# Routing lists from one-hot products, rows fetched block by block, and a rearranged Nystrom stage, in a nine-layer tower

## The chip, the cores and the metric

The kernel runs on one core of one Trainium2 chip. The metric is the device time in microseconds (us) of one execution, from launch to the end of the last core; here one core is all there is. A time of a kernel is the median of several runs. A profile comes from one further execution of its own.

The engines are called as in the profile: PE does matrix products, PEld is its weight loading, DVE the wide vector work, ACT the activations and copies, POOL the slower vector work and the DMAs whose addresses come from data, SP only issues DMAs. Products accumulate in PSUM, eight banks of 128 x 512 floats.

## The reference, cut to what matters

Nine layers run one after the other on 4 images of 256 tokens with 192 features, so on 1024 tokens. Four of them are touched: the Nystrom attention, the two top-2 mixtures of experts (called moe1 and moe3) and the switch layer between them.

```python
# L1 attention: 12 heads of 16, 64 landmarks, Q_lm and K_lm are means over 4 neighbours
kernel1 = softmax(Q @ K_lm.T); kernel2 = softmax(Q_lm @ K_lm.T); kernel3 = softmax(Q_lm @ K.T)
V_inv = K2.T / max(column sums of K2)          # K2 = kernel2
for _ in range(6):
    KV = K2 @ V_inv
    V_inv = 0.25 * V_inv @ (13 I - KV @ (15 I - KV @ (7 I - KV)))
out = (kernel1 @ V_inv @ (kernel3 @ V)) @ w_proj + b_proj + V

# L1 and L3 ffn: 8 experts, two per token
probs = softmax(x @ gate); top_w, top_i = top_k(probs, 2); top_w /= sum(top_w)
out[token] = sum over its two experts e of top_w[e] * (act(x @ w1[e] + b1[e]) @ w2[e] + b2[e])

# L2 ffn: 16 experts, one per token, at most 64 tokens of an image to an expert
routed tokens: x + prob * (relu(n @ wi[e]) @ wo[e]);  others: x + prob * n      # n = normed x
```

## The kernel before, in words

Tokens lie in 8 tiles of 128 partitions. The program is a row of stages (function `stage`); at the end of a stage all engines meet, and the next one begins. Inside a stage every engine has its own written-out program, and semaphores order them. In the PE stages a list `order` names the products, each with the engine ("s" for ACT, "v" for DVE) that takes it out of PSUM; the list gives out the eight banks in turn, so a product waits until the product eight places ahead of it has been taken out.

`nystrom_kernels` computes the three kernels. POOL first clears `max3` and `max1` (L1328, L1329) and then builds `head_ones` and `ident_one`; PE waits for these. PE makes the scores of kernel2 (`k2`) and kernel3 (`k3`, L1359), DVE takes their maxima, and ACT takes the exponentials of `k2` in 24 pieces (L1440). The maxima of `k3` are placed in `max3`, turned by PE (`n3`, L1388) and added to `QL`. DVE takes the maxima of kernel1 (`k1`, `first_max`), divides `kexp` by its sums into `K` (L1505, L1506), and PE turns `K` with a column of sums (`kt`, L1401). Then come the transposed kernels `k3T` and `k1T`, the products of kernel3 with V (`W`, L1415), the column sums of kernel1 (`su`, L1424) and their reciprocals (L1541). `nystrom_invert` runs six rounds in three groups: PE makes products C, E and next (L1593, L1597), DVE subtracts from multiples of the identity (L1623), ACT copies.

A mixture layer has a routing stage (`route_top2` or `switch_route`) and an expert stage (`experts_in_blocks`). Routing takes the logits, a softmax, the best one or two experts as one-hot rows (`pick_first_best`), and counts by two products with a triangle and a full matrix. `Places.find` turns these counts on DVE into a slot for each token and choice; slots come in blocks of 128 that belong to one expert, 23 blocks in all. POOL then scatters every token's row into a list in DRAM, `block_rows`, with one indirect DMA of 128 rows for each tile and choice (L1913): 16 in a top-2 layer, 8 in the switch layer. A row carries in its first column the number of the place to which its result goes back. The list is filled with zeros beforehand, by one DMA in an earlier stage (`reset_rows`, L1903). In moe1 the biases `b2` are added in the routing stage, by products with the gates (L1791, L1796).

The expert stage starts when the scatters have landed: ACT issues five DMAs that read the list into SBUF (L2060), PE turns the rows of two blocks at a time (L2011 to L2013), and for each block makes the hidden rows (L2027, L2032) and the outputs (L2042). The order on PE is turn 0, turn 1, hidden 0, hidden 1, turn 2, outputs 0, and so on. DVE copies the block's w1 out of the resident weights (L2103) and takes the outputs (L2118), POOL scatters them to DRAM (L1990), SP loads w2. At the end `Returned.load` reads the results back with four DMAs (L1928).

Of the kernel before, what the change touches and what calls it, by code (L numbers as in the profile page):

```python
# [24 lines left out]
P = 128  # L25
B, N = 4, 256
T = B * N
# [18 lines left out]
RW = D + 1  # L46
# [75 lines left out]
class Core:  # L122
# [16 lines left out]
    def allocate(self):  # L139
        self.H = self.sb("residual", [P, NT, D])  # L140
        self.XNX = self.sb("normed", [P, NT, RW])
        self.XN = self.XNX[:, :, 1:1 + D]
# [12 lines left out]
        self.zero_row, self.full, self.tri = self.sb("zero_row", [P, RW]), self.sb("full", [P, P]), self.sb("tri", [P, P])  # L155
        self.before = self.sb("before", [P, 16, 16])
        self.multiples, self.slot_number = self.sb("multiples", [P, BLOCKS]), self.sb("slot_number", [P, BLOCKS])
        self.rows_zeroed = self.ctx.enter_context(self.nc.semaphore("rows_zeroed"))
        self.rows_zeroed_at = 0


        names = ["scattered", "returned"] + [f"back{n}" for n in range(4)]
        self.soft = {n: self.ctx.enter_context(self.nc.semaphore(n)) for n in names}
        self.soft_at = {n: 0 for n in names}
        self.block_rows = self.nc.dram_tensor("block_rows", (BLOCKS * P, RW), F32, kind="Internal").ap()
# [163 lines left out]
def tokenizer_patches(c, w):  # L329
# [4 lines left out]
    with ExitStack() as mem:  # L334
        patches = mem.enter_context(nc.sbuf_tensor("patches", [P, STEPS, T], F32))
        convw = mem.enter_context(nc.sbuf_tensor("convw", [P, STEPS, DT], F32))
        with stage(nc, JOB_SEMS + "convw_in0 convw_in1 convw_in2 ident_zero ident_ready tri_full before_full " + PATCH_SEMS
# [344 lines left out]
def constants(c, block, s):  # L682
# [4 lines left out]
    def _(pool):  # L687
        nc.gpsimd.memset(c.zero_row[:, :], 0.0)
# [3 lines left out]
        nc.gpsimd.iota(c.XNX[:, :, 0], pattern=[[2 * P, NT]], base=RETURNS, channel_multiplier=2,  # L692
# [7 lines left out]
        nc.gpsimd.memset(c.ident[:, :], 0.0).then_inc(s["ident_zero"], 1)  # L700

# [8 lines left out]
                                pattern=[[-1, P]], channel_multiplier=1).then_inc(s["ident_ready"], 1)  # L710

# [497 lines left out]
def nystrom_project(c):  # L1209
# [3 lines left out]
    with ExitStack() as mem:  # L1213
        slot_one = mem.enter_context(nc.sbuf_tensor("nys_slot_one", [P, 4], F32))
        one = mem.enter_context(nc.sbuf_tensor("nys_one", [P, 1], F32))
        with stage(nc, JOB_SEMS + "marks_zero marked one_ready v_zero v_cleared") as (block, s):
            jobs = Jobs(c, s, order)
            block.sync(lambda sp: reset_rows(c, sp))
# [70 lines left out]
def nystrom_kernels(c):  # L1289

    nc = c.nc
    with ExitStack() as mem:
# [24 lines left out]
        by_scalar = ("k2", "kt", "k3T", "k1T")  # L1317
        order = [(key, "s" if key[0] in by_scalar else "v") for group in groups for key in group]
        names = JOB_SEMS + "kmax_ready max_zero ones_zero ones_ready k3max_placed k2_ready colsum_took spread_ready dinv_ready"
        with stage(nc, names) as (block, s):  # L1320
# [6 lines left out]
            def _(pool):  # L1327
                nc.gpsimd.memset(max3[:, :, :, :, :], 0.0).then_inc(s["max_zero"], 1)  # L1328
                nc.gpsimd.memset(max1[:, :, :, :, :], 0.0).then_inc(s["max_zero"], 1)  # L1329
# [8 lines left out]
                pool.wait_ge(s["ones_ready"], 5)  # L1338
                pool.wait_ge(s["k2_ready"], 1)
# [4 lines left out]
            def _(pe):  # L1344
                pe.wait_ge(s["ones_ready"], 5)
                for group in groups:
# [37 lines left out]
                    elif kind == "n3":  # L1384
                        hg = group[0][1]
                        pe.wait_ge(s["k3max_placed"], 4)
                        for b in range(B):
                            last[0] = pe.transpose(bank[0][:, b * P:(b + 1) * P], max3[:, b, hg, :, :].rearrange("p r x -> p (r x)"),  # L1388
                                                   c.ident[:, :])
# [19 lines left out]
                    elif kind == "W":  # L1409
                        pe.wait_ge(*jobs.taken(("k3T", HG - 1, 3)))  # L1410
                        for i in range(8):
                            b, p = divmod(8 * group[0][1] + i, PAIRS)
                            for j in range(TPB):
                                tile = TPB * b + j
                                last[0] = pe.matmul(bank[0][:, i * 2 * SLOT:(i + 1) * 2 * SLOT],  # L1415
                                                    k3T[:, tile, 2 * p:2 * p + 2, :].rearrange("p h l -> p (h l)"),
                                                    c.Vslots[:, tile, 2 * p:2 * p + 2, :].rearrange("p h x -> p (h x)"),
                                                    start=(j == 0), stop=(j == TPB - 1))
# [298 lines left out]

def softmax_rows(c, dve, step, s, logits, work, shape):  # L1720

    nc = c.nc
    mx, sm = work
# [19 lines left out]
def route_top2(c, router, gate, slots, block_expert, eps, b2=None, load=None):  # L1743
# [4 lines left out]
    with ExitStack() as mem:  # L1748
# [12 lines left out]
        with stage(nc, JOB_SEMS + "shifted exped picked gates_ready slots_ready second_ready") as (block, s):  # L1761
            jobs = Jobs(c, s, order)
            if load:
                block.sync(load)
# [1287 lines left out]
```

## Time and profile before

| | us |
|---|---|
| median of 3 runs | 1294.96 |
| lowest, highest | 1292.82, 1295.68 |
| profiled execution, its own time | 1292.31 |
| span of that execution, first to last instruction | 1290.6 |
| PE busy, of the span | 1019.9 (79%) |
| DVE, ACT, POOL busy | 526.8, 371.1, 246.4 |
| mean granted clock of PE, share of full | 0.869 |

PE is busy four fifths of the span, but the fifth that is left is not spread evenly: there are stretches where PE stands for ten microseconds and more. The rows below show the stages concerned. Times in them are microseconds from the start of the span.

### The profile page before, as it was taken

What the parts mean: (1) busy time and instruction counts of PE and PEld (TensorE: products, weight loads), DVE (VectorE), ACT (ScalarE), POOL (GpSimd) and SP (SyncE); (2) the same over time, 40 slices, a digit from 0 to 9 for tenths busy, and PEclk for the clock granted to TensorE, in tenths of its full rate; (3) what the DMA queues carried; (4) which work ended last, traced back from release to release, by engine and by line L of the source; (5) the groups of instructions that cost most, each with busy time, mean ns of one, the idle gap of its engine ahead of it and who ended that gap; (6) DMA issues with size and microseconds to landing.
All of it is one profiled execution on the core that took longest, in us unless ns stands there. A gap on an engine that the chain in (4) does not pass through costs nothing. (4 is left out here: it accounts for less than half of the span.)

```text
span 1290.6 us, 21476 instructions
## 1 busy us (share of the span) xinstructions
PE 1019.9 (79%) x8507; PEld 802.6 (62%) x8507; DVE 526.8 (41%) x1281; ACT 371.1 (29%) x850; POOL 246.4 (19%) x268
## 2 busy tenths in 40 slices
PE   7888897798987979855998489439994898509994
PEld 7466485454746779744998264339992555408994
DVE  0483764454236475541222562512225254621222
ACT  0434534233332313212443211202221244403220
POOL 0100694331010000222322000022221000041221
PEclk9888988798997989956999699659996999658997
DMA  9500000000020000086643594054433800026443
GB/s 370 147 1 1 0 1 1 3 1 1 1 71 2 2 3 4 3 168 203 217 151 99 130 206 77 0 169 145 144 125 87 162 1 1 1 65 214 151 151 107
DMA packets 53410, 109.23 MB, mean 85 GB/s; under 512 B 6232, under 2 KB 34768, under 8 KB 53184
## 3 DMA queue, kind: packets, MB, share of 16 engines
q1 hardware_dynamic: 37232, 83.65, 23.5%
q0 software_dynamic: 5856, 13.20, 3.0%
q10 hardware_dynamic: 10224, 11.01, 2.7%
q8 instruction: 68, 1.11, 0.4%
q14 instruction: 30, 0.25, 0.1%
HBM read 89.51 MB, written 18.34 MB: 84 GB/s over the span
## 5 line engine op out<-in xcount | busy, mean ns | idle before, releaser
L2042 PE MATMUL psum<-moe_w,moe_hidden 128*128 128x192 f32 x552 | 99.4, 331 | 0.0
L251 PE MATMUL psum<-ident,normed 128*96 128x128 f32 (+1 forms) x168 | 35.5, 344 | 75.1 <-DVE normed L242 61.6
L2042 PEld LDWEIGHTS psum<-moe_w,moe_hidden 128*128 128x128 f32 x552 | 88.6, 190 | 2.9
L1990 POOL DMA_INDIRECT returned_rows<-moe_rows,moe_goes_to x46 | 48.8, 1062 | 183.3 <-DVE moe_rows L2118 183.3
L2118 DVE TENSOR_SCALAR moe_rows<-psum 128x192 f32<-128x192 f32 x46 | 16.5, 358 | 158.9 <-PE psum L2042 158.9
L251 PEld LDWEIGHTS psum<-ident,normed 128*96 128x96 f32 (+1 forms) x168 | 21.5, 157 | 87.4 <-DVE normed L242 46.0
L2027 PE MATMUL psum<-moe_rowsT,moe_w 128*128 128x128 f32 x552 | 71.6, 281 | 0.0
L2027 PEld LDWEIGHTS psum<-moe_rowsT,moe_w 128*128 128x128 f32 x552 | 69.7, 197 | 0.6 <-ACT moe_rowsT L2070 0.3
L2103 DVE COPY moe_w<-experts_w 128x1158 f32 (+1 forms) x46 | 35.0, 763 | 51.5 <-issue 29.2
L2089 ACT ACTIVATE moe_hidden<-psum,moe_w 128x128 f32<-128x128 f32 x138 | 38.2, 375 | 59.8 <-PE psum L2032 59.8
L2011 PE MATMUL psum<-ident,moe_rows 128*128 128x128 f32 x46 | 15.1, 327 | 49.0 <-DMA moe_rows<-block_rows 49.0
L2042 PE MATMUL psum<-switch_w,switch_hidden 128*128 128x192 f32 x276 | 49.7, 331 | 0.0
L233 ACT ACTIVATE rstd<-mv,eps 128x2 f32<-128x2 f32 x56 | 16.2, 294 | 101.0 <-DVE mv L227 101.0
L2042 PEld LDWEIGHTS psum<-switch_w,switch_hidden 128*128 128x128 f32 x276 | 44.3, 190 | 1.5
L1990 POOL DMA_INDIRECT returned_rows<-switch_rows,switch_goes_to x23 | 25.6, 1113 | 97.5 <-DVE switch_rows L2118 97.5
L2032 PE MATMUL psum<-moe_rowsT,moe_w 64*128 64x128 f32 x552 | 43.2, 289 | 0.0
L2084 ACT ACTIVATE switch_hidden<-psum 128x384 f32<-128x384 f32 x46 | 20.0, 488 | 80.0 <-PE psum L2032 80.0
L2118 DVE TENSOR_SCALAR switch_rows<-psum 128x192 f32<-128x192 f32 x23 | 8.2, 358 | 83.8 <-PE psum L2042 83.8
L2084 ACT ACTIVATE moe_hidden<-psum 128x384 f32<-128x384 f32 x46 | 20.1, 488 | 72.5 <-PE psum L2032 72.5
L2011 PEld LDWEIGHTS psum<-ident,moe_rows 128*128 128x128 f32 x46 | 7.0, 151 | 53.1 <-DMA moe_rows<-block_rows 50.6
L2687 DVE TENSOR_REDUCE att_negmax<-psum 128x4 f32<-128x1024 f32 x24 | 29.2, 1222 | 24.2 <-PE psum L2629 15.9
L370 PE MATMUL psum<-convw,patches 128*128 128x128 f32 x256 | 31.9, 291 | 8.8 <-DMA patches<-patches_dram 8.8
(486 smaller groups left out, 2282.4 us busy)
## 6 DMA issues: line engine op xcount, KB each, us to landing
moe_w<-moe_w_dram SPq DMA_DIRECT2D x46, 576.0 KB, 3.8
switch_w<-switch_w_dram SPq DMA_DIRECT2D x23, 576.0 KB, 3.9
block_rows<-zero_row SPq DMA_DIRECT2D x3, 2219.5 KB, 13.6
experts_w<-moe_w_dram SPq DMA_DIRECT2D x2, 2304.0 KB, 18.7
experts_w<-moe_w_dram SPq DMA_DIRECT2D x6, 768.0 KB, 22.8
experts_w<-switch_w_dram SPq DMA_DIRECT2D x1, 4608.0 KB, 35.1
experts_w<-switch_w_dram SPq DMA_DIRECT2D x3, 1536.0 KB, 38.0
patches<-patches_dram ACTq DMA_DIRECT2D x8, 512.0 KB, 11.9
```

What stands on the lines that cost most here:

```text
L251: last = pe.transpose(jobs.bank(key)[0:n, i * P:(i + 1) * P], self.XN[:, 2 * q + i, lo:lo + n], self.c.ident[:, :])
L370: last = pe.matmul(c.bank[t][:, 0:DT], patches[:, k, t * P:(t + 1) * P], convw[:, k, :], start=(k == 0), stop=(k == STEPS - 1))
L1990: nc.gpsimd.indirect_dma_start(c.returns, at, xs[:, b, 1:1 + D], None).then_inc(soft["returned"], 16)
L2011: pe.transpose(c.bank[6 + g % 2][:, at:at + P], xs[:, b, 1:1 + P], c.ident[:, :])
L2027: pe.matmul(banks[half][:, i * P:(i + 1) * P], r1[u][:, m * P:(m + 1) * P], xT[:, b % RINGX, 0, :], start=(i == 0), stop=False, skip_group ...
L2032: last = pe.matmul(banks[half][:, i * P:(i + 1) * P], r1[u][r, FF + i * P:FF + (i + 1) * P], xT[r, b % RINGX, 1, :], start=False, stop=(i ...
L2042: last = pe.matmul(c.bank[2 * u][:, 0:D], hid[b % 2][:, m, :], r2[b % RING2][:, m, :], start=(m == 0), stop=(m == FT - 1))
L2084: last = nc.scalar.activation(hid[b % 2][:, 3 * half:3 * half + 3, :].rearrange("p m n -> p (m n)"), src[:, 0:HALF], func)
L2089: last = nc.scalar.activation(hid[b % 2][:, m, :], src[:, i * P:(i + 1) * P], func, bias=r1[u][:, FF + HALF + m:FF + HALF + m + 1])
L2103: nc.vector.tensor_copy(r1[b % RING][:, 0:width], c.wres[:, 0:E, 0:width][:, e, :]).then_inc(s["w1_copied"], 1)
L2118: nc.vector.tensor_scalar(xs[:, b, 1:1 + D], c.bank[2 * (b % RING)][:, 0:D], 1.0, None, ALU.mult).then_inc(s["outputs_taken"], 1)
L2687: nc.vector.tensor_reduce(dst, two_banks(("s", j)).rearrange("p x (i k) -> p x i k", i=TPB), AX.X, ALU.max, negate=True).then_inc(s["vecto ...
```

## The change

In the Nystrom stage, PE no longer waits for `head_ones` and `ident_one` before its first product, but before `n3`; `max1` is cleared after them. Two groups of `k3` stand ahead of `k2`. `n3` is now a product with two stacked identities that adds its two halves, so DVE adds once instead of twice. `K` is divided on POOL. `kt` comes after the first `k3T`. `W` is made as 96 products of 64 x 17 instead of 48 of 128 x 64, into one bank, and divided by two DVE instructions instead of twelve. The column sums `su` are copied out by ACT, and their reciprocals are taken in `nystrom_invert`, in 16 pieces between DVE's other work.

In the mixtures, the rows are written to DRAM in token order (`write_rows`, issued at the start of routing), and a list of row numbers is built on the chip: for each tile and choice a 128 x 128 one-hot of the lane (times the pair's number) and a one-hot of the block, multiplied and summed by PE (`place`), turned by a second product (`gather`). POOL then fetches 128 rows at a time with an indirect DMA: two blocks at the end of routing, six at the start of the expert stage, and block b + 8 after the outputs of block b. Softmax over all logits is replaced by exponentials of differences, off the way to the list. The zero fill, the scatter and the reading of the list go. `b2` is added to the outputs of moe1 by DVE, from a copy on all partitions. The w1 loads of moe1 are divided over SP and ACT. The results come back with K DMAs for each two tiles instead of one.

```diff
-        groups = k2 + k3 + [k1[0]] + n3 + [k1[1]] + kt + [k3t[0]] + [k1[2]] + n1[0] + [k3t[1]] + [[("sums",)]] + n1[1]
-        groups += [k3t[2]] + [[("inv",)]] + n1[2] + k1t[0] + k1t[1] + [[("W", n)] for n in range(3)] + k1t[2]
+        groups = k3[:2] + k2 + k3[2:] + [k1[0]] + n3 + [k3t[0]] + kt + [k1[1]] + n1[0] + [k3t[1]] + [[("sums",)]] + [k1[2]]
+        groups += n1[1] + [k3t[2]] + [[("inv",)]] + n1[2] + k1t[0] + k1t[1] + k1t[2] + [[("W",)]]
...
+                pool.wait_ge(s["k2_sums"], 1)
+                nc.gpsimd.tensor_tensor(K[:, :, :], kexp[:, :, :], kinv[:, :].unsqueeze(2).to_broadcast([P, COMBOS, LM]),
+                                        ALU.mult).then_inc(s["k2_ready"], 1)
...
-                pe.wait_ge(s["ones_ready"], 5)
...
+                                for half in range(2):
+                                    h = 2 * p + half
+                                    last[0] = pe.matmul(bank[0][64 * half:64 * half + 64, co * (HD + 1):(co + 1) * (HD + 1)],
+                                                        k3T[:, tile, h, :], c.Vslots[:, tile, h, 0:HD + 1],
+                                                        start=(j == 0), stop=(j == TPB - 1), tile_position=(0, 64 * half))
...
+                    elif kind == "su":
+                        last = nc.scalar.copy(c.k1inv[:, hh, g * BANK:(g + 1) * BANK], bank[0:HF, :])
...
-                        nc.vector.reciprocal(c.k1inv[:, hh, g * BANK:(g + 1) * BANK], jobs.bank(("su", hh, g))[0:HF, :]
...
+                    invert_sums(3 * it)
...
+                        invert_sums(3 * it + 1 + n)
...
+    def fetch(self, b):
+        at = bass.IndirectOffsetOnAxis(ap=self.source[:, b:b + 1], axis=0)
+        self.c.nc.gpsimd.indirect_dma_start(self.xs[:, b, :], None, self.c.token_rows, at).then_inc(
+            self.c.soft[f"rows_in{b // 2}"], 16)
...
+            last = pe.matmul(bank[32 * k:32 * k + 32, 0:P], self.in_block[:, j, :], self.hot[:, j, :], start=(j < 4),
+                             stop=(j >= self.n - 4), tile_position=(0, 32 * k))
...
+        return eng.tensor_scalar(self.hot[:, j, :], self.c.lanes[:, :], self.lane[:, j:j + 1], self.c.pair_ids[:, j:j + 1],
+                                 ALU.is_equal, ALU.mult)
...
+        for j in range(n):
+            if j not in self.by_pool:
+                self.one_hot(nc.vector, j).then_inc(s["vector_hot"], 1)
...
+    def fetch_first(self, pool, s, route):
+        pool.wait_ge(s["source_ready"], 1)
+        pool.wait_ge(self.c.soft["rows_out"], self.c.soft_at["rows_out"])
+        for b in range(FIRST_ROWS):
+            route.fetch(b)
...
-    for t in range(NT):
-        at = bass.IndirectOffsetOnAxis(ap=slots[:, k, t:t + 1], axis=0)
-        c.nc.gpsimd.indirect_dma_start(c.block_rows, at, rows[:, t, :], None).then_inc(c.soft["scattered"], 16)
...
+                for b in range(FIRST_ROWS, AHEAD):
+                    route.fetch(b)
                 for b in range(BLOCKS):
                     pool.wait_ge(s["outputs_taken"], b + 1)
...
+                    if b + AHEAD < BLOCKS:
+                        route.fetch(b + AHEAD)
...
+                        pe.wait_ge(*route.fetched(b))
...
-                act.wait_ge(soft["scattered"], done["scattered"])
-                for n, (lo, hi) in enumerate(CHUNKS):
-                    act.dma_start(xs[:, lo:hi, :], blocks_of(c.block_rows)[:, lo:hi, :]).then_inc(s[f"chunk{n}"], 16)
...
+                        nc.vector.tensor_tensor(xs[:, b, :], c.bank[2 * (b % RING)][:, 0:D], b2[:, e, :], ALU.add
...
+            for k in range(self.K):
+                sp.dma_start(self.outs[:, 2 * n:2 * n + 2, k, :], rows[:, 2 * n:2 * n + 2, k, :]).then_inc(
```

What stands on PE at the start of `nystrom_kernels`, before (KL, QL, KT_feat and QT are landmarks and features of the keys and queries, k_negmax the placed maxima, k the kernel2):

```order
L1359 MATMUL psum<-nys_KL,nys_QL 64x64 x48
L1359 MATMUL psum<-nys_KT_feat,nys_QL 64x256 x48
L1371 MATMUL psum<-nys_KL,nys_QT 128x64 x32
L1388 MATMUL psum<-ident,k_negmax 128x128 x12
L1371 MATMUL psum<-nys_KL,nys_QT 128x64 x32
L1401 MATMUL psum<-ident_and_one,k 64x65 x48
```

The same place on PE in the changed kernel:

```order
L1365 MATMUL psum<-nys_KT_feat,nys_QL 64x256 x16
L1365 MATMUL psum<-nys_KL,nys_QL 64x64 x48
L1365 MATMUL psum<-nys_KT_feat,nys_QL 64x256 x32
L1377 MATMUL psum<-nys_KL,nys_QT 128x64 x32
L1395 MATMUL psum<-ident_and_one,k_negmax 128x64 x12
L1377 MATMUL psum<-nys_QL,nys_KT_feat 128x64 x32
L1408 MATMUL psum<-ident_and_one,k 64x65 x48
```

A third of kernel3's scores moved ahead of kernel2's, and a group of `k3T` (L1377 with QL) now stands where PE waited for `K`.

DVE at the end of `nystrom_kernels` and the start of `nystrom_invert`, before (inv_rest is R, inv_eyes the multiples of the identity, nys_power_and_invT holds A):

```order
L1541 RECIPROCAL nys_k1inv<-psum 96x512 x4
L111 UNCONDITIONAL_BRANCH
L1614 UNCONDITIONAL_BRANCH
L1618 TENSOR_SCALAR inv_eyes<-ident 64x64 x6
L1631 TENSOR_TENSOR nys_power_and_invT<-psum,nys_dinv 128x8x64
```

The same engine in the first round of `nystrom_invert` in the changed kernel:

```order
L1638 TENSOR_TENSOR nys_power_and_invT<-psum,nys_dinv 128x8x64
L1623 SCALAR_TENSOR_TENSOR inv_rest<-nys_power_and_invT,inv_eyes 128x512
L1631 RECIPROCAL nys_k1inv<-nys_k1inv 96x128
L1623 SCALAR_TENSOR_TENSOR inv_rest<-psum,inv_eyes 128x512 x3
L1631 RECIPROCAL nys_k1inv<-nys_k1inv 96x128
L1623 SCALAR_TENSOR_TENSOR inv_rest<-psum,inv_eyes 128x512 x3
```

The four long reciprocals ahead of the stage's end became 16 short ones, three in a round.

POOL in the routing of moe1 and the first block, before (the ISA rows clear semaphores of the stage that ended):

```order
L1768 IOTA second_rows 128x8
L1913 DMA block_rows<-normed,moe_slots 2944x193 x8
L1913 DMA block_rows<-second_rows,moe_slots 2944x193 x8
L111 UNCONDITIONAL_BRANCH
L110 ISA x11
L1983 UNCONDITIONAL_BRANCH
L1990 DMA returned_rows<-moe_rows,moe_goes_to 6144x192
```

The same place on POOL in the changed kernel:

```order
L1807 MEMSET sums 128x32 x4
L1849 TENSOR_SCALAR hot<-lanes,lane,pair_ids 128x128 x4
L1748 DMA moe_rows<-token_rows,moe_source 128x192 x2
L110 UNCONDITIONAL_BRANCH
L109 ISA x16
L2072 UNCONDITIONAL_BRANCH
L1748 DMA moe_rows<-token_rows,moe_source 128x192 x6
L2079 DMA returned_rows<-moe_rows,moe_goes_to 6144x192
```

Sixteen indirect DMAs ahead of the stage's end became two, with six more behind it, ahead of the first return.

## Rows read from the trace of the kernel before

**Rows 1.** Windows: one expert loop, moe1; columns of the answer's head.

```profile
core 0: us, PE busy (x) PEld busy (x) DVE busy (x) ACT busy (x) POOL busy (x), PEclk, DMA share, GB/s
...
599.50:706.60 107.10, 107.05 (x886) 101.19 (x885) 23.48 (x47) 44.59 (x150) 27.46 (x29) 0.99 0.53 176
```

**Rows 2.** Timeline of `nystrom_kernels`: start, duration, engine, instruction, idle before it.

```profile
389.45 2.84 PE L1359 MATMUL psum<-nys_KL,nys_QL 32*64 32x64 f32 x96 [6.58 <-POOL ident_and_one L1337]
...
412.52 5.18 PE L1401 MATMUL psum<-ident_and_one,k 64*64 64x65 f32 x96 [3.07 <-DVE k L1506]
...
433.40 10.93 PE L1415 MATMUL psum<-nys_Vslots,k3T 128*128 128x64 f32 x96
...
447.27 12.99 DVE L1541 RECIPROCAL nys_k1inv<-psum 96x512 f32<-96x512 f32 x4 [1.82 <-PE psum L1424]
```

**Rows 3.** Timeline of one round of `nystrom_invert` on PE.

```profile
503.54 5.42 PE L1593 MATMUL psum<-nys_power_and_invT,inv_rest 64*64 64x128 f32 x96
...
508.78 5.77 PE L1597 MATMUL psum<-inv_rest,nys_power_and_invT 64*64 64x64 f32 x192
...
514.38 5.42 PE L1593 MATMUL psum<-nys_power_and_invT,inv_rest 64*64 64x128 f32 x96
```

**Rows 4.** Timeline of moe1's routing, to the first hidden rows.

```profile
558.25 0.22 DVE L1810 COPY probs<-psum 128x64 f32<-128x64 f32 x1 [7.52 <-PE psum L1783]
...
570.52 1.22 POOL L1913 DMA_INDIRECT block_rows<-normed,moe_slots  x1 [18.56 <-issue]
...
589.79 0.96 POOL L1913 DMA_INDIRECT block_rows<-second_rows,moe_slots  x1 [0.30 <-issue]
...
599.49 2.50 PE L2027 MATMUL psum<-moe_rowsT,moe_w 128*128 128x128 f32 x12
```

**Rows 5.** Timeline of the switch layer's routing, to the first hidden rows.

```profile
827.67 0.29 DVE L2439 COPY sw_probs<-psum 128x128 f32<-128x128 f32 x1 [4.22 <-PE psum L2412]
...
853.03 8.94 ACTq L2060 DMA_DIRECT2D switch_rows<-block_rows  x5
...
862.65 2.93 PE L2027 MATMUL psum<-switch_rowsT,switch_w 128*128 128x128 f32 x12 [1.26 <-ACT switch_rowsT L2067]
```

**Rows 6.** Timeline of moe3's routing, to the first hidden rows.

```profile
1123.75 0.22 DVE L1810 COPY probs<-psum 128x64 f32<-128x64 f32 x1 [7.47 <-PE psum L1783]
...
1154.93 0.96 POOL L1913 DMA_INDIRECT block_rows<-second_rows,moe_slots  x1 [0.31 <-issue]
...
1165.42 2.90 PE L2027 MATMUL psum<-moe_rowsT,moe_w 128*128 128x128 f32 x12
```

**Rows 7.** Timeline at the end of moe1's loop and the next stage's start.

```profile
707.22 0.96 POOL L1990 DMA_INDIRECT returned_rows<-moe_rows,moe_goes_to  x1 [0.99 <-DVE moe_rows L2118]
711.05 1.92 SPq L1928 DMA_DIRECT2D moe_outs<-returned_rows  x4
711.07 1.28 ACT L195 ACT_TABLE_LOAD   x1 [6.91 <-PEq L111]
```

**Rows 8.** Windows in moe1's routing: columns as in Rows 1.

```profile
571.00:576.00 5.00, 3.01 (x12) 2.00 (x13) 2.36 (x7) 0.00 (x0) 3.79 (x5) 0.50 1.09 200
576.00:581.00 5.00, 4.34 (x14) 3.83 (x12) 2.22 (x4) 0.00 (x0) 3.78 (x5) 0.50 0.24 81
```

**Rows 9.** DMA issues: count, median us from issue to landing.

```profile
returned_rows<-moe_rows,moe_goes_to POOLq DMA_INDIRECT x46, 3.4
block_rows<-normed,moe_slots POOLq DMA_INDIRECT x16, 2.5
```

**Rows 10.** Groups of instructions by form: busy us, mean ns of one, idle before.

```profile
L242 DVE TENSOR_SCALAR normed<-tok_residual,mv,rstd 128x128 f32<-128x128 f32 x40 | 12.6, 357 | 0.7
L1737 DVE TENSOR_TENSOR eq<-probs,moe_gate 128x64 f32<-128x64 f32 x4 | 0.9, 224 | 0.1
```

**Rows 11.** Timeline where POOL and DVE run together, softmax attention.

```profile
993.17 2.65 POOL L2491 MEMSET att_V<- 128x3072 f32 x1
993.33 2.51 DVE L2529 COPY att_qk_bias<-cols 128x3 f32<-128x3 f32 x1
```

More of the change, by code:

```diff
@@ L710, in _ @@
                                 pattern=[[-1, P]], channel_multiplier=1).then_inc(s["ident_ready"], 1)
+        for k in range(4):
+            pool.wait_ge(s["gather_step"], k + 1)
+            nc.gpsimd.affine_select(out=c.gather32[:, :], in_=c.gather32[:, :], compare_op=ALU.not_equal, fill=1.0, base=-32 * k,
+                                    pattern=[[-1, 32]], channel_multiplier=1).then_inc(s["gather_step"], 1)
 DILATIONS = [(1, 2, 4), (1, 1, 1), (4, 8, 16), (8, 16, 32), (32, 64, 128), (64, 128, 64), (64, 128, 256), (1, 100, 200),
@@ L1624, in minus, with invert_sums @@
                         [P, PER, LM]), ALU.mult, ALU.add)
+                pieces = [(hh, slice(at, at + P)) for hh in range(2) for at in range(0, T, P)]
+                def invert_sums(n):
+                    for hh, z in pieces[n:n + 1]:
+                        nc.vector.reciprocal(c.k1inv[:, hh, z], c.k1inv[:, hh, z])
                 for it in range(ITERS):
@@ L1745, in route_top2 @@
+PLACES = [(("count",), "v"), (("place",), "v"), (("gather",), "v")]
+def route_top2(c, router, gate, route, eps, load=None):
     nc = c.nc
@@ L1785, in _ @@
                     elif key[0] == "count":
[L1786 to L1797 removed]
+                        last = places.count(pe, bank, s)
+                    elif key[0] == "place":
+                        last = places.place(pe, bank, s)
+                    else:
+                        last = places.gather(pe, bank, s)
                     last.then_inc(s["product_ready"], 1)
@@ L1801, in _ @@
             def _(act):
-                nc.scalar.copy(second[:, :, 1:RW], c.XN).then_inc(s["second_ready"], 1)
-                act.wait_ge(s["shifted"], 1)
-                nc.scalar.activation(probs[:, :, :], probs[:, :, :], ACT.Exp).then_inc(s["exped"], 1)
+                write_rows(c, act, 1, c.XN)
+                if load:
+                    load[1](act)
+                act.wait_ge(s["shifted"], 2)
+                nc.scalar.activation(rest[:, :, :], rest[:, :, :], ACT.Exp).then_inc(s["exped"], 1)
+                nc.scalar.activation(m2[:, :], m2[:, :], ACT.Exp).then_inc(s["exped"], 1)
             @block.vector
@@ L1820, in _ @@
-                nc.vector.tensor_tensor(chosen[:, :, :], one1[:, :, :], one2[:, :, :], ALU.add).then_inc(s["picked"], 1)
-                dve.wait_ge(*jobs.ready(("count",)))
-                places.find(dve, step, jobs, (one1, one2), slots, block_expert)
+                step.then(pick_best(c, step, logits[:, :, :], tops[:, 0, :], eq[:, :, :], one1, rank, shape))
+                step.then(nc.vector.scalar_tensor_tensor(rest[:, :, :], one1, -3.0e38, logits[:, :, :], ALU.mult, ALU.add))
+                step.then(pick_best(c, step, rest[:, :, :], tops[:, 1, :], eq[:, :, :], one2, rank, shape))
@@ L1828, in _ @@
                     step.then(nc.vector.tensor_tensor(m[:, :], m[:, :], tot[:, :], ALU.mult))
-                if b2 is not None:
-                    for one, m in ((one1, m1), (one2, m2)):
-                        step.then(nc.vector.tensor_tensor(one[:, :, :], one[:, :, :], m[:, :].unsqueeze(2).to_broadcast(
-                            shape), ALU.mult))
-                    nc.vector.tensor_tensor(gates[:, :, :], one1[:, :, :], one2[:, :, :], ALU.add).then_inc(
-                        s["gates_ready"], 1)
-                    for g in range(2):
-                        dve.wait_ge(*jobs.ready(("turn", g)))
-                        nc.vector.tensor_copy(gatesT[:, g * BANK:(g + 1) * BANK], jobs.bank(("turn", g))[0:E, :]
-                                              ).then_inc(s["vector_took"], 1)
-                    add_rows(c, dve, step, jobs, s, "out")
```

512 lines of the change are left out of this document (280 added, 232 removed).

## The prediction

> **What bounds the kernel now.** I read the table of engines first, then the windows by stage, then the timelines of the stages touched. PE is busy 79% of the span, but unevenly. In moe1's expert loop PE is busy 107.05 us of 107.10, at a granted clock of 0.99 [rows 1], so a block costs 107.1 / 23 = 4.66 us and the loops are bound by PE, whose work there the change leaves alone. What can be won lies where PE stands. In the routing of moe3 the logits reach DVE at 1123.75, the last scatter is issued at 1154.93 and the first hidden rows are made at 1165.42 [rows 6]: 41.7 us. In moe1 that way is 558.25 to 599.49 [rows 4], in the switch layer 827.67 to 862.65 [rows 5]. In `nystrom_kernels` PE stands 6.58 us for POOL's `ident_and_one`, makes `kt` late, and the stage ends behind four reciprocals that take 12.99 us [rows 2].
>
> **Nystrom kernels: -19.** (a) Head. PE starts when the stage starts, not 6.58 us later [rows 2]. Two of the six `k3` groups now stand ahead of `k2`, so ACT's exponentials of `k2` begin only some 3 us earlier, not 6.58, but fewer `k3` groups come behind them and wait for the banks that these exponentials hold. So most of the start arrives at the placed maxima of `k3`: bounds -3 and -6.58, taken -6.4, since the groups moved ahead are those that would wait. (b) `kt` starts at 412.52 after 3.07 idle for DVE's `K` [rows 2]. Now POOL divides while DVE does `first_max`, and `k3T` fills PE: -2.0. (c) `kt`'s 96 records take 5.18 us, 54 ns each, whereas 192 records of `nystrom_invert` take 5.77, 30 ns each [rows 2, 3]. After no idle time `kt` may run near the latter: between 0 and -2.3, taken -2.3 since PE is busy ahead of it. (d) The middle of the stage, +0.5 for more ACT work in a row. (e) `W`: 96 records of 128x64 in 10.93 us now; then 192 halves of 64 columns of weights. By the 30 ns of rows 3 they take 5.8, by the present 113 ns apiece 21.6. Half the columns are loaded per piece, so I take the same 10.9. (f) The stage ends at 460.26 behind four reciprocals of 3.25 each [rows 2]; ACT's four copies take their place and the last ends about 0.6 after its product, an estimate by the shorter of such copies. Before, DVE began 1.82 after its previous work, on the first `su` [rows 2], and three of the four reciprocals, 9.7, stood behind the last product, with most of a fourth hidden; 3.25 + 9.74 less some 2.5 of products and the 0.6: -9.9. Sum -20.1; -19 with a microsecond for semaphores of the new order.
>
> **Invert: +1.6.** The first products come straight after work, not after some 10 us of standing, -1.0. The 12.99 us of reciprocals [rows 2] come back here as 16 pieces of 12.99 / 16 = 0.81. A round lasts 503.54 to 514.38, 10.84 us, in which PE's two groups alone take 5.42 + 5.77 with their overlap: the round is PE's [rows 3], and DVE, which only feeds it, has room for three pieces, 2.4. One piece of the three stands between subtractions for which PE waits, and I let 0.5 of its 0.81 show: five rounds, +2.6. Bounds: 0 if all of it hides, +13.3 if none does.
>
> **Routing: -38.8.** New DVE chain from logits to the list: 18 small steps at 0.255 (a 128x64 form is busy 224 ns [rows 10], its successor starts 0.03 later) = 4.6; the count on PE and 13 steps of `find`, 5.5; 12 one-hots on DVE at 0.28 to 0.36 (the 128x128 form of rows 10 is busy 357 ns) = 3.4; copy of `place`, turn, source, 1.9: 15.4 us (before, the logits to the first scatter took 570.52 - 558.25 = 12.3 [rows 4]). From the list on, the same sum stands in each layer: two fetches at 1.25 = 2.5 (16 scatters stand 589.79 - 570.52 = 19.27 apart, 1.28 each [rows 4]), POOL's way through the barrier 2.5 (after POOL's last indirect DMA, 707.22 + 0.96, ACT stands until 711.07 [rows 7], 2.9), clearings of semaphores and first issue 1.6, the third fetch 1.3, its landing 2.9 (returns land in 3.4, scatters in 2.5 [rows 9]), turn 1.3: +12.1. In moe3 the list is ready at 1123.75 + 15.3 = 1139.0 and hidden rows begin at 1151.1, not 1165.42: -14.3. In the switch layer there are eight pairs instead of 16 and one choice: 827.67 + 11.9 = 839.6, then 851.9 instead of 862.65, -10.8; the five chunk DMAs that ACT issues in 8.94 us [rows 5] go. In moe1 the list would be ready at 573.5 and hidden rows at 585.6. But the expert weights stream there at 200 GB/s until about 576 (DMA share 1.09, then 0.24 [rows 8]), and are joined by 1.57 MB of token rows and 0.79 MB of `b2` copies, 2.4 MB / 200 GB/s = 12 us if all of it lies ahead of the last weights: 576 to 588. With DVE's w1 copy I take 585.8, -13.7. Removed with the scatters are PE's `b2` products in moe1 and the zero fill, neither of which the end waits for.
>
> **Tail and loops: +1.0.** The read-back takes eight DMAs instead of four in moe1 and moe3, 0.48 each on SP (four in 1.92 [rows 7]); the first pair comes one issue later, twice. In the loop POOL gains a fetch per block: 1.3 + 1.3 + 0.6 of 4.66, DVE in moe1 one addition in 3 us of slack: nothing. Fetch b + 8 is issued some 18 us before its turn against 3.4 for a landing; if this cover went, PE would stand in each of 45 fetched blocks.
>
> **Sum.** -19 + 1.6 - 38.8 + 1.0 = -55.2. The profiled execution took 1292.3, so 1237.1; the median of the runs lies 2.65 above it: 1239.8, called 1240.
>
> **Rivals.** (A) POOL and DVE get in each other's way. While POOL cleared `att_V` for 2.65 us, a DVE copy of three columns lasted 2.51 [rows 11]; others in the trace ran freely beside POOL. If POOL's four one-hots and its division stand against DVE's, the one-hots of two top-2 layers and the switch serialize, 2.4 + 2.4 + 1.2, that is +6: 1246. The Trainium skill (SBUF — State Buffer, "SBUF: two separate sides") says that the second port pair is held for a whole instruction and the other engine blocks; by that rule the sum would be 1246, and the trace agrees for the copy of rows 11. (B) A cover is thinner than I took it: the reciprocals cost 2 us a round instead of 0.5 (+8), or moe1's weights come 5 us later; 1245 to 1248. (C) `W` runs at the 30 ns of rows 3 a piece, 5.8 us: -5, 1235. The Trainium skill (TensorEngine Tiling (Array Packing), "Key Properties") says that different tiles load weights and multiply in parallel; no row before shows this for 128 x 64 halves, and by it `W` would come out as here. (D) The list gains nothing: the one-hots, PE's small products, two barriers' worth of clearings and late landings eat the scatters' share, so that only the Nystrom part is left, 1240 + 38.8 = 1278.6. (E) Slower: the fetches come late in the loops. Each indirect DMA then makes PE stand, and the clock falls to the lower level (1.2 of 2.4 GHz), as in the stretch where PE had stood (granted clock 0.50 [rows 8]). A loop of 107 us wholly at that level costs up to 107 more; half a loop, 54 us, eats the gain, so this decides when half of one of three loops runs at 0.50. A full loop gives 1240 + 107 = 1347. Against it speak 18 us of lead against a landing of 3.4 [rows 9].
>
> **How the numbers follow.** Forecast 0.58, A 0.15, B 0.11, C 0.09, D 0.04, E 0.03. The range reaches from C with the reciprocals hidden and a little more, 1235 - 2.6 - 3 = 1229, to A and B together, 1240 + 6 + 9 = 1255, and leaves out D, E and the far bounds of `W` and of the reciprocals. A measurement of this kernel tells 0.2%, 2.6 us, from no change. A to D are all faster than 1292.4; only E is slower. So faster 0.95, within 0.2% 0.02 (E at its turning point, or D with losses elsewhere), slower 0.03.
>
> **What would show it.** In the changed profile: in `nystrom_kernels` no wait of PE for `ident_and_one` at its start, `kt` below 4 us, `W` near 11, the stage some 19 us shorter, invert rounds of 11.3; the list ready 15 us after the logits in moe3, first hidden rows some 27 after them, loops of 107 us at a clock of 0.99; in moe1 the first hidden rows behind the weights. A loop longer than 108 us, rounds of more than 12 us or a list later than 18 us after the logits would make it wrong.

## The result, and the profile after

| | before | after |
|---|---|---|
| median of the runs, us | 1294.65 | 1265.61 |
| lowest, highest | 1292.82, 1295.68 | 1263.51, 1266.35 |
| profiled execution, its own time | 1292.31 | 1266.35 |
| span of that execution | 1290.6 | 1264.6 |

The ratio is 0.9775 with a 95% interval of 0.9758 to 0.9791. The kernel became 29.0 us faster, where 55 were forecast, and the time lies above the range of 1229 to 1255. The sign was right, the size about half.

Cut at the same points in both traces, the span's -26.0 us is made of these pieces:

| piece, in order of time | forecast | measured |
|---|---|---|
| `nystrom_kernels` (first product of the inversion) | -19 | 460.57 to 448.70: -11.9 |
| inversion and what follows, to moe1's logits | +1.6 | +1.1 |
| moe1, logits to first hidden rows | -13.7 | 41.24 to 35.23: -6.0 |
| switch layer, the same | -10.8 | 34.98 to 28.30: -6.7 |
| moe3, the same | -14.3 | 41.67 to 29.84: -11.8 |
| the three loops, to the end of the last return's issue | 0 | 0.0, -1.4, +0.1 |
| last return to the next stage, three times | 0 | +1.6, +1.3, +1.3 |
| read-back and what follows, to the next logits or the end | +1.0 | +4.3, +1.7, +0.4 |

Here is PE's timeline in the Nystrom stage after, where [rows 2] stand before (start, duration, instruction, idle before it):

```profile
383.80 1.96 PE L1365 MATMUL psum<-nys_KT_feat,nys_QL 32*64 32x256 f32 x32 [0.92 <-PEq L110]
...
391.69 1.09 PE L1365 MATMUL psum<-nys_KT_feat,nys_QL 32*64 32x256 f32 x16 [2.75 <-ACT k L1448]
395.24 1.98 PE L1365 MATMUL psum<-nys_KT_feat,nys_QL 32*64 32x256 f32 x16 [2.45 <-ACT k L1448]
397.15 3.69 PE L1377 MATMUL psum<-nys_KL,nys_QT 32*128 32x64 f32 x64
400.77 5.38 PE L1395 MATMUL psum<-ident_and_one,k_negmax 128*128 128x64 f32 x24
...
409.70 4.90 PE L1408 MATMUL psum<-ident_and_one,k 64*64 64x65 f32 x96
...
438.41 5.78 PE L1424 MATMUL psum<-nys_Vslots,k3T 128*64 128x17 f32 x192
444.12 3.63 PE L1432 MATMUL psum<-nys_k1T,head_ones 128*32 128x512 f32 x24
448.70 3.02 PE L1597 MATMUL psum<-nys_KT 64*64 64x64 f32 x96 [0.94 <-PEq L110]
```

The 6.58 us at the head are gone, and the end of the stage follows 4.6 us after the first column sum instead of 14.4. But from 395 PE stands no longer and still takes long: `n3` needs 5.38 us, where twelve transposes took 1.53. The windows of the same stretch say why (columns as in [rows 1]; the granted clock is the third number from the right):

```profile
389.00:394.00 5.00, 1.09 (x16) 0.60 (x16) 3.84 (x7) 5.00 (x37) 0.56 (x1) 0.93 0.01 3
...
400.00:406.00 6.00, 6.00 (x40) 5.85 (x38) 3.23 (x6) 0.00 (x0) 2.28 (x1) 0.50 0.02 4
406.00:409.70 3.70, 3.70 (x65) 3.50 (x64) 0.42 (x1) 0.00 (x0) 0.00 (x0) 0.50 0.00 0
...
414.50:420.00 5.50, 4.96 (x140) 4.64 (x136) 3.60 (x7) 0.57 (x2) 0.00 (x0) 1.00 0.01 3
...
424.50:430.00 5.50, 5.50 (x77) 5.13 (x73) 3.67 (x6) 0.00 (x0) 0.00 (x0) 0.50 0.00 0
```

PE stands twice for ACT's exponentials (2.75 and 2.45 us); then it is busy without a gap at a granted clock of 0.50, the 1.2 GHz level, up to 413, and again stands at 0.50 to 0.57 from 421 to 434. Before, PE stood at the same place too, but for 0.84 and 2.46 us, and the stretch behind these waits ran at 0.96 (two rows of the timeline and one window):

```profile
395.44 1.09 PE L1359 MATMUL psum<-nys_KT_feat,nys_QL 32*64 32x256 f32 x16 [0.84 <-ACT k L1440]
398.99 4.29 PE L1359 MATMUL psum<-nys_KT_feat,nys_QL 32*64 32x256 f32 x48 [2.46 <-ACT k L1440]
...
403.00:409.70 6.70, 5.86 (x144) 5.23 (x140) 5.98 (x15) 0.00 (x0) 0.00 (x0) 0.96 0.02 4
```

In the routing of moe3, where [rows 6] stand before, the rows of three engines after:

```profile
1107.82 0.23 DVE L1983 COPY logits<-psum 128x64 f32<-128x64 f32 x1 [7.32 <-PE psum L1958]
1121.99 1.22 POOL L1748 DMA_INDIRECT moe_rows<-token_rows,moe_source  x1 [3.63 <-DVE moe_source L1901]
1123.52 0.96 POOL L1748 DMA_INDIRECT moe_rows<-token_rows,moe_source  x1 [0.30 <-issue]
1126.55 0.45 PE L2101 MATMUL psum<-ident,moe_rows 128*128 128x128 f32 x1 [5.07 <-PEq L110]
1128.29 1.35 POOL L1748 DMA_INDIRECT moe_rows<-token_rows,moe_source  x1 [3.81 <-issue]
1129.94 0.95 POOL L1748 DMA_INDIRECT moe_rows<-token_rows,moe_source  x1 [0.30 <-issue]
1136.32 0.47 PE L2101 MATMUL psum<-ident,moe_rows 128*128 128x128 f32 x1 [8.26 <-DMA moe_rows<-token_rows,moe_source]
1137.66 2.77 PE L2117 MATMUL psum<-moe_rowsT,moe_w 128*128 128x128 f32 x12
```

The list is ready 13.9 us after the logits, sooner than forecast. Then PE turns the first two blocks at 1126.55 and stands 8.26 us for the rows of blocks 2 and 3, whose fetches POOL has issued by 1130.89; the later of the two lands 5.4 us after that. Only behind this second turn stand the first hidden rows. In moe1 the same place:

```profile
563.50 0.95 POOL L1748 DMA_INDIRECT moe_rows<-token_rows,moe_source  x1 [0.30 <-issue]
571.09 0.45 PE L2101 MATMUL psum<-ident,moe_rows 128*128 128x128 f32 x1 [9.78 <-PEq L110]
572.83 0.94 POOL L1748 DMA_INDIRECT moe_rows<-token_rows,moe_source  x1 [8.38 <-issue]
...
581.39 0.47 PE L2101 MATMUL psum<-ident,moe_rows 128*128 128x128 f32 x1 [8.78 <-DMA moe_rows<-token_rows,moe_source]
582.72 2.35 PE L2117 MATMUL psum<-moe_rowsT,moe_w 128*128 128x128 f32 x12
```

Besides the wait of 8.78 us, the expert stage itself starts 6.6 us after POOL's last fetch of the routing (564.45 to 571.09), against 2.1 in moe3 (1124.48 to 1126.55).

At the end of moe1's loop, where [rows 7] stand before:

```profile
690.42 0.97 POOL L2079 DMA_INDIRECT returned_rows<-moe_rows,moe_goes_to  x1 [0.98 <-DVE moe_rows L2200]
695.86 5.46 SPq L2022 DMA_DIRECT2D moe_outs<-returned_rows  x8
```

From the end of the last return to the read-back it is 4.5 us, where it was 2.9.

### The profile page after: what moved, and what is told of

Same layout as the page of the kernel before. It is cut to its first block and busy times, and to the rows that moved or that the text cites. A ratio compares the mean times of both kernels' runs of the same rounds, so it can differ in the third digit from the quotient of the medians.

```text
span 1264.6 us, 21987 instructions
## 1 busy us (share of the span) xinstructions
PE 1034.8 (82%) x8683; PEld 814.6 (64%) x8683; DVE 523.3 (41%) x1276; ACT 370.3 (29%) x854; POOL 286.4 (23%) x324
## 5 line engine op out<-in xcount | busy, mean ns | idle before, releaser
L1748 POOL DMA_INDIRECT moe_rows<-token_rows,moe_source x46 | 45.7, 993 | 32.4 <-issue 25.0
L2204 DVE TENSOR_SCALAR moe_rows<-psum 128x192 f32<-128x192 f32 x23 | 8.2, 357 | 84.7 <-PE psum L2132 84.7
L2200 DVE TENSOR_TENSOR moe_rows<-psum,moe_b 128x192 f32<-128x192 f32 x23 | 8.2, 358 | 83.4 <-PE psum L2132 83.4
L2079 POOL DMA_INDIRECT returned_rows<-switch_rows,switch_goes_to x23 | 24.5, 1064 | 68.7 <-DVE switch_rows L2204 68.7
## 6 DMA issues: line engine op xcount, KB each, us to landing
patches<-patches_dram SPq DMA_DIRECT2D x8, 512.0 KB, 18.9
```

The lines of the kernel that those rows point to most:

```text
L1748: self.c.nc.gpsimd.indirect_dma_start(self.xs[:, b, :], None, self.c.token_rows, at).then_inc(self.c.soft[f"rows_in{b // 2}"], 16)
L2079: nc.gpsimd.indirect_dma_start(c.returns, at, xs[:, b, :], None).then_inc(soft["returned"], 16)
L2204: nc.vector.tensor_scalar(xs[:, b, :], c.bank[2 * (b % RING)][:, 0:D], 1.0, None, ALU.mult).then_inc(s["outputs_taken"], 1)
```

## The experiments

Each is compared with the changed kernel, 1265.6 us, by its median; stretches are cut from the traces as in the table above.

**Each part alone.** e1 is the kernel before with `nystrom_kernels` and `nystrom_invert` of the changed one, e2 the changed kernel with these two of before.

> The kernel before with the changed Nystrom stage alone. In the trace of the changed kernel the stage nystrom_kernels is 11.9 us shorter and the inversion 0.9 longer, so theory A (what the two parts of the change give adds up) expects 1294.7 - 11 = 1283.7, with the products after the third kernel's maxima at half the granted clock (0.50) as there. Theory B (the Nystrom part gives the 19 - 1.6 = 17.4 us of the prediction and the routing spoils it later) expects 1277.

> The changed kernel with the Nystrom stage of before. Theory A, by the stages of the changed trace (logits to first hidden rows 6.0, 6.7 and 11.8 us shorter; some 4.7 lost in the ends of the loops and some 5 in clock and small waits), expects 1294.7 - 15 = 1280. The prediction's own sum for routing, tail and loops (-38.8 + 1.0) expects 1257.

e1 took 1285.79 us (ratio to before 0.9943, 0.9922 to 0.9964), e2 1274.92 (0.987, 0.9834 to 0.9906). Against the kernel before as it ran beside them, 1293.86, that is -8.1 and -18.9, in sum -27.0, where the whole change gave -29.0. The nine runs of e1 lie between 1282.6 and 1290.6, so the parts add up as far as they can be told apart. Both lie nearer to theory A (1283.7 and 1280) than to B (1277 and 1257). The Nystrom stage alone is as long as in the changed kernel (64.89 and 64.90 us from its first product to the inversion), so the routing has no part in its missing gain.

**The start of the loops.** e3 lets PE make the first hidden rows ahead of the second turn:

```diff
                 turn(0)
-                turn(1)
                 for b in range(BLOCKS):
                     hidden(b)
-                    if b % 2 and (b + 3) // 2 < len(GROUPS):
-                        turn((b + 3) // 2)
+                    if b % 2 and (b + 1) // 2 < len(GROUPS):
+                        turn((b + 1) // 2)
```

and ACT takes the turned rows in the same order.

> The changed kernel with PE making the hidden rows of blocks 0 and 1 before it turns the rows of blocks 2 and 3 (each later pair is turned one pair later too). Theory C, that the start of a loop waits for the third and fourth fetch (8.3 to 8.8 us of PE idle behind the first turn in each of three layers), expects some 7 us off each layer: 1265.6 - 21 = 1245. Rival D, that the weights or the copy of w1 are late as well, so that hidden rows can't begin sooner, expects under 3 us in each layer, 1257 or more; if the shorter lead of the turns makes PE wait in the loop, the loops (108.7 us) grow and the gain is lost there.

It took 1244.91 us, -20.7. Logits to hidden rows became 25.9, 18.9 and 21.4 us: 9.4, 9.4 and 8.5 shorter. The loops became 2.9, 2.3 and 1.3 longer, since the second turn still waits a little. On PE in moe1:

```profile
571.76 0.45 PE L2101 MATMUL psum<-ident,moe_rows 128*128 128x128 f32 x1 [9.86 <-PEq L110]
...
573.95 2.93 PE L2117 MATMUL psum<-moe_rowsT,moe_w 128*128 128x128 f32 x12 [0.68 <-ACT moe_rowsT L2152]
...
581.77 0.33 PE L2101 MATMUL psum<-ident,moe_rows 128*128 128x128 f32 x1 [0.94 <-DMA moe_rows<-token_rows,moe_source]
```

Theory C holds: weights and the copies of w1 allow hidden rows some 9 us sooner than the changed kernel makes them.

e4 sets `FIRST_ROWS` from 2 to 4, so that four blocks are fetched ahead of the stage's end.

> The changed kernel with four blocks fetched in the routing stage instead of two. Theory C1, that the landing of the third and fourth fetch is slow (5.4 to 6.2 us) because it is issued together with the first loads of w2, expects: POOL 2.5 us later at the barrier, but the four blocks landed when the stage starts, hidden rows 5.5 us sooner in moe3 and the switch layer, 4 in moe1: 1265.6 - 15 = 1251. Rival C2, that a fetch lands in 5 us wherever it is issued, expects 2.5 us in each layer: 1258.

It took 1254.65 us, -11.0, between the two theories. The starts came 8.5, 6.5 and 5.5 us sooner, as C1 has it, but the third turn now waits, and the loops grow by 2.0, 4.7 and 0.7. The late rows moved on by one pair. The third and fourth fetch, now issued ahead of the stage's end, landed 1.6 to 1.9 us after their issue in the switch layer and moe3, and the fifth and sixth, at the old place of the third and fourth, 4.7 to 6.9 us after theirs. So a fetch does not take 5 us wherever it is issued, which speaks against C2; what makes it slow at that place the next run shows.

e7 holds back w2 until those rows are there:

```diff
                 for b in range(BLOCKS):
                     e = sp.value_load(expert_of(b), min_val=0, max_val=E - 1)
+                    if b == 0:
+                        sp.wait_ge(*route.fetched(2))
```

> The changed kernel with SP's first load of w2 held back until the third and fourth block of rows have landed, in all three layers. Theory C1 (the landing of 5.4 to 6.2 us is contention with the loads of w2) expects a landing of 2.5 to 3 us, hidden rows some 3 us sooner in each layer, 1265.6 - 8 = 1257. Rival C2 (the landing is what a fetch takes) expects no change, or later first outputs.

It took 1252.22 us, -13.4. In moe3:

```profile
1121.21 0.95 POOL L1748 DMA_INDIRECT moe_rows<-token_rows,moe_source  x1 [0.30 <-issue]
...
1123.80 0.47 PE L2103 MATMUL psum<-ident,moe_rows 128*128 128x128 f32 x1 [4.47 <-DMA moe_rows<-token_rows,moe_source]
```

The fourth fetch is issued by 1122.16 and PE has the rows at 1123.80, 1.6 us later instead of 5.4 (1.7 instead of 6.2 in moe1). Hidden rows came 4.4, 4.4 and 3.8 us sooner after the logits. So a fetch lands slowly here because SP's loads of w2, 576 KB each, are issued beside it. C1 holds, C2 falls.

**The late start of moe1's stage.** e8 takes b1's small pieces out of the stretch, e9 most of the weights.

> The changed kernel with b1 of moe1 (1024 pieces of 24 bytes) loaded during the Nystrom projection into a tile of its own, and copied into the resident weights by POOL in the routing stage. In the changed trace moe1's expert stage starts 6.6 us after POOL's last instruction of the routing, just when the DMA queues run empty (571 us); in moe3 and the switch layer it starts after 2.1. Theory G, that the change of stage waits while the queues are full and that these small pieces keep them full, expects the start some 4 us sooner and the kernel at 1261. Rival H, that the stage waits for something else (semaphores to clear, as many as 16), expects no change.

e8 took 1263.79 us, -1.8, with the runs of both kernels overlapping (1262.04 to 1265.70). The stage starts 6.1 us after POOL's last fetch instead of 6.6; b2 and w1 still fill the queues to about 567.5, half a microsecond before that start. Inconclusive by itself.

> The changed kernel with most of moe1's resident weights left out: rows 96 to 191 of w1, b1 and b2 are zeros written by POOL and DVE instead of DMAs, so the output isn't the reference's; 2.3 MB are still loaded. The queues then run empty some 10 us before the routing ends. Theory G (the change of stage waits while the DMA queues are full) expects moe1's expert stage to start 2.1 to 2.8 us after POOL's last fetch of the routing, as in moe3 and the switch layer, not 6.6, and hidden rows some 4.5 us sooner after the logits (35.2 in the changed kernel). Rival H (something in the stage's own end) expects 6.6 as before.

One execution, 1263.0 us; the trace decides here:

```profile
564.64 0.96 POOL L1748 DMA_INDIRECT moe_rows<-token_rows,moe_source  x1 [0.30 <-issue]
...
567.63 0.45 PE L2107 MATMUL psum<-ident,moe_rows 128*128 128x128 f32 x1 [5.18 <-PEq L110]
```

PE starts 2.0 us after POOL's last fetch, and hidden rows come 29.7 us after the logits instead of 35.2. With full DMA queues the start is 4.6 us later, as theory G has it. But what is slow is not the change of stage. Here is the second of the two fetches that POOL issues in the routing, with its time from start to landing, in moe1 and moe3 of the changed kernel and in e9:

```profile
moe_rows<-token_rows,moe_source POOLq DMA_INDIRECT x1, 7.2
...
moe_rows<-token_rows,moe_source POOLq DMA_INDIRECT x1, 2.6
...
moe_rows<-token_rows,moe_source POOLq DMA_INDIRECT x1, 2.6
```

That puts the landing at 570.68, 1126.14 and 567.22, and PE's first turn stands 0.41 us behind it each time, in the switch layer and in e8 as well. SP and POOL, whose first work in the stage needs no rows, keep their distance too: in moe1 1.36 and 2.15 us with full queues, 1.33 and 2.15 in e9. So the stage begins at a fixed distance from the landing of the fetches issued before it, and the 4.6 us are that landing: the slow fetch of e7 again, beside moe1's own weights instead of w2. The Trainium skill (Runtime: NRT & Kernel Launch, "Instruction fetch mechanics") says that after a branch out of the loaded window code has to come by DMA before execution goes on; no such wait shows here, as PE's 0.41 us are the same with full queues and with empty ones.

**The clock in the Nystrom stage.** e5 gives PE something to do while it waits:

```diff
+                    if group in k3[4:]:
+                        pe.wait_ge(*jobs.taken(k3[2][0]))
+                        for _ in range(8 if group == k3[4] else 10):
+                            pe.matmul(jobs.bank(k3[2][0])[:, 0:P], c.ident[:, :], c.ident[:, :], start=True, stop=True)
                     for key in group:
                         jobs.bank_free(pe, key)
```

> The changed kernel with 18 products of the identity with itself on PE, into a bank whose scores have been taken, at the two places where PE waits for the exponentials of kernel2 (2.75 and 2.45 us idle, after which the granted clock is 0.50 from 394 to 414 and again from 421 to 434 us). Nothing else changes. Theory E, that this idle time costs the clock and the clock costs the Nystrom stage its missing gain, expects a granted clock near 1.0 from 394 on, the 16.4 us of PE work behind it (to 413) done in 10 to 11 where POOL's division and the maxima let it, and the stage 5 to 8 us shorter: 1259. Rival F, that the products only lengthen PE's queue and the stage is bound by DVE and ACT, expects 1265 to 1268.

It took 1249.59 us, -16.0, where 6.6 were expected. PE's timeline and one window of it:

```profile
389.29 2.05 PE L1357 MATMUL psum<-ident 128*128 128x128 f32 x16 [0.66 <-DVE k_max L1485]
391.27 1.09 PE L1369 MATMUL psum<-nys_KT_feat,nys_QL 32*64 32x256 f32 x16
...
397.85 2.86 PE L1399 MATMUL psum<-ident_and_one,k_negmax 128*128 128x64 f32 x24
...
402.78 3.02 PE L1412 MATMUL psum<-ident_and_one,k 64*64 64x65 f32 x96
...
434.19 3.02 PE L1601 MATMUL psum<-nys_KT 64*64 64x64 f32 x96 [0.94 <-PEq L110]
```

```profile
400.00:406.00 6.00, 5.87 (x175) 5.63 (x178) 2.00 (x8) 3.16 (x7) 0.88 (x1) 1.00 0.01 3
```

The granted clock stays at 1.00 through the whole stage, `n3` takes 2.86 us instead of 5.38, `kt` 3.02 instead of 4.90, and the stage 51.0 us instead of 64.9. Theory E holds, with 13.9 us as its price, and F falls.

e6 undoes one piece, `n3` as transposes with two additions:

```diff
-                            last[0] = pe.matmul(bank[0][:, b * LM:(b + 1) * LM], max3[:, b, hg, :, :]..., ident_one[:, 0:LM], ...)
+                            last[0] = pe.transpose(bank[0][:, b * P:(b + 1) * P], max3[:, b, hg, :, :]..., c.ident[:, :])
```

> The changed kernel with the maxima of kernel3 turned as before (12 transposes and two additions on DVE for each of three groups, instead of 12 products with the stacked identities and one). In the changed trace the products take 5.38 us at a granted clock of 0.50, before the transposes took 1.53 at a higher one. Theory: on PE's path, some 2.5 us shorter, 1263. Rival: the second addition (0.42 each) and the clock eat it, no difference.

It took 1258.66 us, -7.0, and the stage 57.1 us, 7.8 less. `n3` itself accounts for 2.6 of that:

```profile
400.95 2.82 PE L1395 MATMUL psum<-ident,k_negmax 128*128 128x128 f32 x12
404.52 2.01 PE L1377 MATMUL psum<-nys_QL,nys_KT_feat 32*128 32x64 f32 x64 [0.74 <-DVE nys_QL L1519]
```

From 404.52 the records show the full clock again, ten microseconds sooner than in the changed kernel (3.69 to 2.01 for the same 64 records). That it comes back sooner here is seen, not explained, and it falls again later in the stage (0.66 from 430 to 440).

**Together.** e10 joins e3, e5 and e8; e11 adds e6 and e7.

> The changed kernel with hidden rows of blocks 0 and 1 ahead of the second turn, the 18 products that fill PE's wait in the Nystrom stage, and b1 loaded early. If the gains add up: 1265.6 - 20.7 - 16.0 - 1.8 = 1227. If the start of moe1's loop is bound by the weights once hidden rows stand first, b1's 1.8 us become more, 1225; if they share a cause, 1232 or more.

> The last kernel with, besides, the maxima of kernel3 turned by transposes, and the first load of w2 held back until the third and fourth block of rows have landed. With PE at the full clock the products with the stacked identities take 2.86 us for three groups against 1.5 for transposes, of which the second addition gives back part; the second turn then waits about 1 us less in the loop. Expected 1 to 2 us below the last kernel in the same call; the rival, that the first outputs now wait for w2, gives 1 to 3 us above it.

e10 took 1229.99 us (ratio to before 0.9512, 0.9484 to 0.9539), 35.6 below the changed kernel and the best of all; the three gains by themselves add up to 38.5. e11 took 1235.60: not below, but 5.6 above. Its Nystrom stage is 56.3 us long, 5.2 more than e10's. With the transposes PE stands for the additions, and the clock falls behind that (0.72 from 400 to 406):

```profile
396.10 1.50 PE L1405 MATMUL psum<-ident,k_negmax 128*128 128x128 f32 x12
399.55 2.27 PE L1387 MATMUL psum<-nys_QL,nys_KT_feat 32*128 32x64 f32 x64 [1.95 <-DVE nys_QL L1529]
401.74 4.31 PE L1418 MATMUL psum<-ident_and_one,k 64*64 64x65 f32 x96
```

That makes 2.0 of the 5.2 us. The other 3.2 are lost at the stage's end, where `W` takes 6.89 us instead of 5.78 and the column sums 5.76 instead of 3.63, at a granted clock of 0.74 from 424 to 437; why the clock falls there once more is open. So the same piece that came with a gain of 7 us in e6 came with a loss of 5 here, and a wait of 1.95 us that the slower products had covered is a part of it. Holding back w2 brings nothing once hidden rows stand first (first hidden rows 26.5, 18.8, 21.3 us after the logits against 26.3, 18.8, 21.7).

## Why the prediction was wrong

**Routing, -38.8 against -24.5: the step that failed is the sum behind the list, "+12.1".** The list itself came as forecast or sooner: 14.0, 11.6 and 13.9 us after the logits, against 15.3, 11.9 and 15.3. From the list to hidden rows it then took 21.2, 16.7 and 16.0 us. The sum had one landing of 2.9 us, for the third fetch. PE waits for the fourth as well (+1.3), and that one lands 5.4 to 6.2 us after its issue because w2 is loaded at the same time; e7 shows 1.6 to 1.7 without it. The landings of [rows 9] were medians of other moments, and the loads of w2, which SP issues when the stage starts, were not looked at as company for a fetch that had moved to just this place. e3 shows the larger fault of the new program: nothing but PE's order puts the second turn ahead of the first hidden rows. In moe1 the first two fetches land late as well, by 4.6 us, beside the expert weights, where the sum had them covered by POOL's 2.5 us through the barrier. There the prediction set the arrival of the weights as the bound, 585.8, but e3 shows hidden rows starting 2.2 us after the stage does: the weights hold up the rows' fetches, not the hidden rows themselves. Three sums of the prediction are off by a little, with no part in this: 839.6 + 12.1 is 851.7 and not 851.9, five rounds of 0.5 us are 2.5 and not 2.6, and 16 pieces of 0.81 us are 13.0 and not 13.3.

**Nystrom kernels, -19 against -11.9: the step that failed is the price of PE's work in the middle of the stage, (c) for `kt` and no term at all for `n3`.** The ends came right. The head gave -6.05 (maxima placed at 399.1 instead of 405.15) against -6.4, the reciprocals -9.8 against -9.9. `W` came out as in rival C: 192 pieces in 5.78 us, 30 ns each, -5.2 that the forecast had not taken; without this luck the stage would have gained 6.7. The Trainium skill (TensorEngine Tiling (Array Packing), "Key Properties") has different tiles loading weights and multiplying in parallel; the 30 ns apiece agree with that, but the pieces also have 17 columns where they had 64, which the forecast left out of (e), and no run separates the two. In between the forecast had -3.8 without `W`, and the trace has some +9.2. `kt` was taken near 2.9 us "since PE is busy ahead of it" and took 4.90. The products that replace the transposes of `n3` had no term; they took 5.38 us instead of 1.53, and 2.86 at the full clock in e5. The other work there was priced as if it kept the clock it had before. PE was busy ahead of it, but the granted clock was 0.50, after waits of 2.75 and 2.45 us; before, the stretch of `n3` and the score products behind it stood at 0.96 (403 to 409.7), and that of `kt` at 0.57 (412.5 to 418). e5 shows the price of the clock: 13.9 us, about the 13 that are missing here.

**Tail and loops, +1.0 against some +9.** The eight read-backs delay the first turn after moe1 by 1.3 us rather than 0.5. The end of each loop grew by 1.3 to 1.6 us, which the prediction had at nothing: it counted POOL's queue within the loop and not at its end. And 2.9 us went to the switch layer's logits, whose products took 6.98 us instead of 4.04 at the lower clock; e1, with routing and read-back of before, has the same 6.98, and e2, with the Nystrom stage of before, too, so it can't be laid to one part; only one trace of the kernel before shows the 4.04. What sets it is open, and so are the 1.7 us of the attention, where the first score products too met a lower clock (0.58 against 0.67 in the first eight microseconds of each).

**Invert, +1.6 against +0.9.** A round lasts 11.17 us instead of 10.84 [rows 3], 0.33 and not 0.5 for each.

**Rivals.** A did not come: DVE's twelve one-hots took 3.26 us, 0.27 each, while POOL made its own four; blocking of the kind cited there is not seen in this place. B's reciprocals did not show. D (the list gains nothing) and E (late fetches in the loops) did not come: the loops kept 108.7, 110.1 and 109.2 us. C's `W` came, but its 5 us were eaten by the clock. What made the size wrong was in none of the rivals: a wait for rows that the change itself put at the head of each loop, and a clock lost to waits that were short.

## What to carry to other kernels

When a transfer moves, ask what is issued or still queued in the same microsecond, and take its landing from there, not from a median over the loop. When a wait falls away, price what follows at the clock that the remaining waits will leave it: read the granted clock of the stretch behind each wait of PE, and try idle products there before anything cleverer. And when a list is split into early and late parts, put the work that needs only the early part first in every queue that it passes.

## What was not expected of the hardware

- Two waits of 2.75 and 2.45 us were followed by 18 us of unbroken work at a granted clock of 0.50; 18 products without use in these waits kept it at 1.00 and saved 13.9 us.
- An indirect fetch of 128 rows landed 1.6 to 1.9 us after its issue with no such company; in the changed kernel it took 4.6 to 6.2 us beside loads of 576 KB from another queue, and 6.2 to 7.2 beside moe1's weights.
- A stage began at a fixed distance behind the landing of the fetches that POOL had issued ahead of it: PE's first product 0.41 us behind the second of two, in three layers, whether that landing took 1.7 us or 6.2. SP and POOL, whose first work there needs no rows, kept their distance too.
- From POOL's last return to the next stage it took 2.6 us with 23 indirect DMAs in moe3's stage, 3.9 with 44 and 3.7 with 42 (e4): some 0.06 to 0.08 us for each. The landing of the last return is not it: it came 1.4 us after its issue both before and after. That the number of DMAs is the cause is argued from these three, and wasn't tried by itself.
